# Value projections one visit earlier, into three value buffers in turn

### What is the reference?

```python
h = x @ W1 + b1
h = jnp.swapaxes(h.reshape(B, S, H, 3 * d), 1, 2)
q, k, v = (h[..., :d], h[..., d:2 * d], h[..., 2 * d:])
w = jnp.einsum('bhqd,bhkd->bhqk', q, k) / dk
...
w = jax.nn.softmax(w * mask - (1.0 - mask) * NEG_BIG, axis=-1)
a = jnp.einsum('bhqk,bhkd->bhqd', w, v)
```

### What does the change do?

The values of batch `b` from the third batch on (`b` = 2 to 7) are projected in visit `4b - 4` and no longer in visit `4b - 3`; those of batch 1 stay in visit 1. Their copy out of the bank by ScalarE moves with them. There are three value buffers where there were two, and GpSimd clears the third in visit 3. The wait of the copy for the last reader of its buffer goes to the batch three back.

```diff
--- before.py
+++ after.py
@@ -46,6 +46,7 @@
 
 RSQRT_BITS = float(0x5F3759DF)
 NBUF = 3
+NV = 3
 DV = D + 1
 GP = 2
 DW = GP * DV
@@ -60,6 +61,13 @@
 
 HP = 2
 PRIME_HID, PRIME_Y = 2 * HP, 3
+
+
+def valued_in(s):
+
+    if s == 1:
+        return 1
+    return (s + 4) // 4 if s % 4 == 0 and 4 <= s <= 24 else 0
 
 
 def first_misc(s):
@@ -69,13 +77,13 @@
     if s == 0:
         return [("xT", 2)]
     if s == 4:
-        return [("lgT", 1)]
+        return [("lgT", 1), ("v", 2)]
     if s % 4 == 2 and 2 <= s <= 22:
         return [("q", (s + 6) // 4)]
     if s % 4 == 3 and 3 <= s <= 23:
         return [("k", (s + 5) // 4)] + ([("lg", 0)] if s == 3 else [])
-    if s % 4 == 1 and s <= 25:
-        return [("v", (s + 3) // 4)]
+    if valued_in(s):
+        return [("v", valued_in(s))]
     return []
 
 
@@ -227,14 +235,14 @@
             q_st[i] = sb(f"q_st{i}", [P, NG, S], F32R, attn)
             k_st[i] = sb(f"k_st{i}", [P, NG, S], F32R, attn)
         VB = H // GP * DW
-        v_wide = [sb(f"v_wide{i}", [P, NB * (GP * VB + DW)], F32, attn) for i in range(2)]
+        v_wide = [sb(f"v_wide{i}", [P, NB * (GP * VB + DW)], F32, attn) for i in range(NV)]
 
         def v_rows(i, kb, g, j):
             at0 = kb * (GP * VB + DW) + g % GP * VB + (g // GP * HG + j) * DW
             return v_wide[i][:, at0:at0 + DW]
 
         def v_rows_out(b):
-            return v_wide[b % 2][:].rearrange("p (a r) -> p a r", r=VB + DV)[:, :, 0:VB].rearrange("p a (h c) -> p a h c", c=DW)[:, :, :, 0:D]
+            return v_wide[b % NV][:].rearrange("p (a r) -> p a r", r=VB + DV)[:, :, 0:VB].rearrange("p a (h c) -> p a h c", c=DW)[:, :, :, 0:D]
 
         def v_filled(i):
             return v_wide[i][:].rearrange("p (a r) -> p a r", r=VB + DV)[:, :, 0:VB].rearrange("p a (h c) -> p a h c", c=DW)
@@ -626,6 +634,12 @@
             pool.wait_ge(v_cleared, 2)
             for i in range(2):
                 pool.memset(v_filled(i)[:, :, :, D], 1.0).then_inc(v_cleared, 1)
+
+            def last_values_cleared():
+                pool.memset(v_wide[NV - 1][:], 0.0).then_inc(v_cleared, 1)
+                pool.wait_ge(v_cleared, 5)
+                pool.memset(v_filled(NV - 1)[:, :, :, D], 1.0).then_inc(v_cleared, 1)
+
             pool.iota(expert_no[:], pattern=[[1, NX]], base=0, channel_multiplier=0, allow_small_or_imprecise_dtypes=True)
             pool.iota(nowhere[:], pattern=[[2, 2], [1, 2]], base=0, channel_multiplier=0, allow_small_or_imprecise_dtypes=True)
             pool.iota(block_start[:], pattern=[[BLK, NBLK]], base=0, channel_multiplier=0,
@@ -777,6 +791,8 @@
                     late_scales()
                 if s == 2:
                     normal_rows(EARLY + 2)
+                if s == 3:
+                    last_values_cleared()
                 if s == 5:
                     earlier_tiles()
                 if s == SLOTTED:
@@ -981,7 +997,7 @@
                         src = probs[n % 2][:, 8 + j // 2, j % 2 * w:(j % 2 + 1) * w]
                     else:
                         src = probs_by_block[n % 2][:, 0, j, :]
-                    ins = pe.matmul(dst, v_rows(b % 2, kb, g, j), src, start=(kb == 0 and part.start == 0 and n % GP == 0), stop=(kb == 2), skip_group_check=True)
+                    ins = pe.matmul(dst, v_rows(b % NV, kb, g, j), src, start=(kb == 0 and part.start == 0 and n % GP == 0), stop=(kb == 2), skip_group_check=True)
                 if kb == 2:
                     ins.then_inc(av_full, 1)
 
@@ -1093,8 +1109,8 @@
                     project((s + 5) // 4, 1)
                     if s == 3:
                         logits_by_token(0)
-                if s % 4 == 1 and s <= 25:
-                    project_values((s + 3) // 4)
+                if valued_in(s):
+                    project_values(valued_in(s))
                 if scored:
                     scores(s, (8,))
                 if unit(s, 4):
@@ -1339,8 +1355,10 @@
             def values_out(b):
                 i = ST_NO["v", b]
                 act.wait_ge(st_full, i + 1)
-                if b >= 2:
-                    act.wait_ge(av_full, NG * (b - 1))
+                if b == NV - 1:
+                    act.wait_ge(v_cleared, 2 * NV)
+                if b >= NV:
+                    act.wait_ge(av_full, NG * (b - NV + 1))
                 act.activation(v_rows_out(b), st_banks[:, i % 3, :].rearrange("p (a h d) -> p a h d", h=H // GP, d=D), ACT.Copy).then_inc(st_free, 1)
 
             def router_out(half_of):
@@ -1447,8 +1465,8 @@
                     whole((s + 5) // 4, 1)
                     if s == 3:
                         logits_out(0)
-                if s % 4 == 1 and s <= 25:
-                    values_out((s + 3) // 4)
+                if valued_in(s):
+                    values_out(valued_in(s))
                 exponents(s, (8, 9))
                 if s >= 1 and s % GP == 0:
                     results_out_of(s - 1)
```

### What does the profiler show before the change?

One profiled execution on the slowest core, in us unless ns is written; L12 is line 12 of the kernel. 1 busy time (PEld: TensorE's weight loads), 2 busy tenths in 40 slices (PEclk: granted clock), 3 DMA queues, 4 the chain that ended last, 5 costly groups with the idle time before them and its releaser, 6 DMA issues.

```text
span 492.3 us, 13498 instructions
## 1 busy us (share of the span) xinstructions
PE 478.6 (97%) x4523; PEld 326.8 (66%) x4524; DVE 373.0 (76%) x688; ACT 353.7 (72%) x769; POOL 332.7 (68%) x422
## 2 busy tenths in 40 slices
PE   7999999999999999999999999999999999999995
PEld 3445545454454545555444499999999999877772
DVE  6888789989989989899993376666666666367884
ACT  2578888778768888888888666666666666567662
POOL 6677646534669888898888547777787866774532
PEclk9999999999889999999999999999999999999997
DMA  6547433311203654532211222222222224184652
GB/s 182 182 132 228 187 140 125 112 66 57 97 19 116 212 171 155 143 124 98 63 40 57 64 69 70 80 70 80 70 70 75 70 73 141 39 234 132 191 149 64
DMA packets 55900, 54.68 MB, mean 111 GB/s; under 512 B 8432, under 2 KB 42576, under 8 KB 55600
## 3 DMA queue, kind: packets, MB, share of 16 engines
q1 hardware_dynamic: 50736, 44.12, 29.1%
q0 software_dynamic: 4544, 9.35, 5.7%
q10 hardware_dynamic: 576, 0.62, 0.4%
HBM read 20.77 MB, written 18.68 MB: 80 GB/s over the span
## 4 chain that ended last, share of the span: by engine, by line
PE 81%; ACT 4%; DVE 4%; POOL 4%; issue 2%; DMA 2%; SPq 1%; ACTq 1%; POOLq 0%; DVEq 0%
PE av_bank L984 16%; PE st_banks L957 14%; PE av_bank L1187 11%; PE mx_pair L1172 4%; PE mx_pair L1174 4%; PE mx_pair L1173 4%; ACT probs L1392 2%; DVE neg_max L1731 2%; PE st_banks L1155 2%; PE st_banks L1172 2%; PE mx_pair L931 2%; PE st_banks L1174 2%; PE st_banks L1173 2%; PE mx_pair L994 2%; PE mx_pair L941 2%
## 5 line engine op out<-in xcount | busy, mean ns | idle before, releaser
L1731 DVE TENSOR_REDUCE neg_max<-mx_pair 128x2 fp32r<-128x256 f32 (+3 forms) x256 | 201.2, 818 | 22.0 <-PE mx_pair L941 17.2
L1392 ACT ACTIVATE probs<-st_banks 128x512 f32<-128x512 f32 (+1 forms) x384 | 177.9, 529 | 41.8 <-PE st_banks L957 39.4
L957 PE MATMUL st_banks<-q_st,k_st 32*128 32x384 f32 (+3 forms) x512 | 114.2, 396 | 3.4 <-DMA q_st<-m_sq 1.3
L957 PEld LDWEIGHTS st_banks<-q_st,k_st 32*128 32x128 f32 x512 | 58.7, 184 | 78.3 <-ACT probs L1392 57.5
L798 POOL DMA_INDIRECT y_tok<-y_sb,y_rows x78 | 76.9, 986 | 44.6 <-ACT y_sb L1505 23.5
L984 PE MATMUL av_bank<-probs,v_wide 128*18 128x128 f32 (+2 forms) x1272 | 95.1, 390 | 0.0
L931 PE MATMUL mx_pair<-k_st,q_st 31*128 31x256 f32 (+3 forms) x512 | 89.6, 387 | 0.9 <-DVE neg_max L1731 0.9
L697 POOL DMA_INDIRECT sorted_x<-xn_rows,slot_idx x64 | 63.0, 984 | 13.5 <-issue 12.9
L1187 PE MATMUL av_bank<-edn,hidT 128*128 (+1 forms) x468 | 58.7, 275 | 0.0
L656 POOL TENSOR_SCALAR_AFFINE_SELECT probs<-probs 128x1024 f32<-128x1024 f32 x32 | 34.9, 1092 | 31.0 <-ACT probs L1392 30.7
L1187 PEld LDWEIGHTS av_bank<-edn,hidT 128*128 128x128 f32 (+1 forms) x468 | 55.3, 191 | 0.3 <-issue 0.3
(11 more groups left out here) (228 smaller groups left out, 895.1 us busy)
## 6 DMA issues: line engine op xcount, KB each, us to landing
sorted_x<-zeros SPq DMA_DIRECT2D x13, 387.0 KB, 3.6
xg<-sorted_x SPq DMA_DIRECT2D x39, 129.0 KB
q_st<-q_hi SPq DMA_DIRECT2D x14, 256.0 KB
k_st<-k_hi SPq DMA_DIRECT2D x14, 256.0 KB
picked<-y_tok SPq DMA_DIRECT2D x14, 256.0 KB, 3.9
egu<-in_e_gu SPq DMA_DIRECT2D x2, 1408.0 KB, 7.6
x_all<-in_x SPq DMA_DIRECT2D x8, 256.0 KB, 3.8
q_st<-m_sq SPq DMA_DIRECT2D x128, 2.0 KB
```

The lines of the kernel that those rows point to most:

```text
L957: ins = pe.matmul(st_banks[:, i % 3, lo:lo + w], k_st[buf][32 * j:32 * j + 32, g, kb * P:(kb + 1) * P], q_st[buf][32 * j:32 * j + 32, g, k ...
L1392: act.activation(dst, src, ACT.Exp, scale=SCALE).then_inc(st_free, 1)
L1731: ins = dve.tensor_reduce(neg_max[:, g, 0, h:h + 2, qb], mx_pair[i % 2][:, :, lo:lo + (qb + 1) * P], AX.X, ALU.max, negate=True)
```

### What were the times without the change?

| | before |
|---|---|
| median time of 3 runs | 491.31 us (491.3 to 491.41) |
| the profiled execution's own time | 494.03 us |
| its span | 492.3 us |
| granted TensorE clock, mean | 0.987 |
| PE busy | 478.6 us (97%) |
| VectorE busy | 373.0 us (76%) |
| ScalarE busy | 353.7 us (72%) |
| GpSimd busy | 332.7 us (68%) |

### What was predicted before the run?

VectorE was taken to pace the loop of visits; moved gaps cancel, as do visits 8 and 12, and cheaper transposes save 0.8 us: 491.3 - 0.8 = 490.5, shaded to 490.7 us, range 489.2 to 492.3.

### Did it help?

New time over old: 0.9962, so close to no change.

The changed kernel takes 490.54 us (median of 20 runs, 489.12 to 491.99) against 492.44 us for the kernel before (20 runs, 488.66 to 495.79). The ratio is 0.9962, with a 95% interval of 0.9945 to 0.9979. So it is faster by 1.9 us, or 0.4%, and its times lie much closer together. The fastest runs of the two hardly differ: 489.12 and 488.66 us. The profiled execution of the changed kernel took 489.14 us, its span is 487.4 us.

The account below looks back on a forecast made before the run.

Parts of the forecast that it names:

- VectorE paces the visits and a projection opens a gap of 0.54 us: Loop of visits: VectorE sets the pace; moving the projection removes a 0.54 us gap and costs 0.55 one visit earlier, cancelling.
- the transposes of finished batches cost half once the values are gone, 0.8 us in all: Odd visits rid of values: transposes lose perhaps half their 0.39 us cost, about 0.2 in each of four batches, 0.8 together.
- the clock plays no part: Whole kernel: never stated; the forecast sum has no term for TensorE's granted clock.
- visits 4 and 5 come out even: Visits 4 and 5: nothing expected from moving the projection there.
- the projection in visit 8 costs nothing: Visit 8: routing on VectorE may hide the projection, which gives up to 0.5 us.
- visit 12 pays 0.5 us and visit 13 wins nothing: Visit 13, 11.36 us and held by GpSimd, has its projection free now; visit 12 will pay 0.5, cancelling visit 8's gain.
- The way to the other side: ScalarE's extra copy delays exponents and masks: gap 0.8 us in six visits, transposes no cheaper, about 493.0 us; slower: chance 0.22.

### Why was the prediction right about the time and wrong about the reason?

**The main cause.** The gain of 1.9 us is TensorE's granted clock and not the schedule. Over 84 runs of the kernel before the mean clock was 0.990, and 50 of them were at 0.991 or less; over 32 runs of the changed kernel it was 0.997, and none was. Across the runs of before, 0.001 of mean clock goes with 0.36 us (a straight line through the 84 pairs of time and clock), so the 0.0068 by which the means differ are worth an estimated 2.4 us. The changed schedule takes some of it back. At full clock (runs listed at 1.000) the kernel before took 489.24 us (median of 4 runs) and the changed one 489.61 (of 9); at 0.997 they took 490.09 (of 5) and 490.69 (of 14). 2.4 less 0.4 is 2.0, against 1.9 measured.

**What the move has to do with the clock** is less firmly shown. Three things speak for the projection in an even visit that had none. With unused projections added to visits 8, 12, 16, 20, 24, 26 and 28 of the kernel before, and nothing taken out, the mean clock was 0.997 (12 runs) against 0.990. With the values of batches 2 to 7 taken out, and nothing put in, it was 0.984, and that kernel, with less work, was no faster: 494.08 us against 492.33, a ratio of 1.0036 (0.9994 to 1.0078). And in eleven profiled executions of ten kernels (the changed one was profiled twice) the clock fell eight times in visits 8 to 28, each time in a visit that had no projection in that kernel (8, 12, 16 twice, 17, 20, 24, 26).

Two things limit it. With unused projections in visits 8, 12, 16, 20 and 24 alone, which are the visits that the change fills in this stretch, the mean was 0.992 against 0.989 of before beside it, with single runs of either from 0.981 to 1.000: that putting work in where the change does is enough by itself is not shown. And the change does not make the visits without a projection fewer, it moves them: visits 9, 13, 17, 21 and 25 of the changed kernel have none. They are longer (7.58 us against 6.53) and hold eight transposes of 128x128. In the two profiles of the changed kernel the clock held there. In the kernel without the late values it fell once in such a visit, 17, and in three of the eleven profiles it fell in visit 29, which has transposes and no projection in every kernel here.

**That VectorE paces the visits and a projection opens a gap of 0.54 us** was right: visit 24 went from 6.53 to 7.04 us with a gap of 0.53, visit 25 from 8.08 to 7.58. This cancels, as forecast.

**That the transposes of finished batches cost half once the values are gone, 0.8 us in all**, was the step that failed. The visit after them stayed at 6.78 us (6.77 before), and visit 25 lost 0.50 us, the price of the values and no more. With the transposes alone it is still 0.19 us longer than visit 27, which has no guest. The term measured 0.0: having the visit to themselves did not make them cheaper.

**That the clock plays no part** was not said but taken for granted: the sum has no term for it. It was worth the 2.4 us.

**That visits 4 and 5 come out even** was wrong: together they took 16.48 us instead of 15.85. The router's result comes out ahead of the values there, and VectorE stood idle for 1.53 us in front of one maximum instead of 0.54; with 0.06 us won in visit 6 that is 0.57 us lost. **That the projection in visit 8 costs nothing** was right: visit 8 took 7.07 us in both kernels (not 7.4, as the text on the profile before has it), and visit 9 fell from 8.76 to 8.25. That routing is what hides it was not tested. **That visit 12 pays 0.5 us and visit 13 wins nothing** was right at full clock: 6.91 to 7.40 and 8.98 to 8.92 us, against the kernel with only the third buffer added. But the reason given for visit 13's 11.36 us, that GpSimd holds it, was false: at full clock it takes 8.98 us, of which GpSimd is busy for 7.10 and VectorE for 8.50, and the other 2.4 us were the half clock. Summed, visits 4 to 13 lose 0.5 us and visits 14 to 28 0.1, near the 0.4 us at full clock. With batch 4's values left in visit 13, and all others moved, visit 12 pays nothing, and the four runs at full clock took 488.78 to 488.98 us.

**The way to the other side**, a gap of 0.8 us from ScalarE's extra copy, did not come: the gap is 0.53 us.

So that 490.7 us was close to 490.54 is luck. The sum started from 491.3 us, the median of three runs, where 20 runs of the kernel before gave 492.44, and it took off 0.6 us for a saving that was not there, where 1.9 us came by the clock. Two errors of about 1.2 us cancelled. There was a hint: the profile before showed a mean clock of 0.987 and two eights in the slices where the longest visit lies, and the prediction read the visit's length without its clock.

The Trainium skill, "TensorE: Matmul & The Clock Gate", section "What's actually happening", says that the throttled state is the default and that activity releases it. The runs agree in kind: seven unused projections more went with a mean clock of 0.997 instead of 0.990. The same page of the Trainium skill, section "Part 4: PE-mode transpose", says that a transpose does not count as TensorE being busy in the same way. No run here isolates this: in the kernel with the late values left out the clock fell in a visit with eight transposes and no projection (0.50 from 170 us on), but while TensorE was waiting 1.8 us for a transfer, and in the profiles of the changed kernel it held through five such visits.

**What stays open.** Why an empty visit loses the clock in one execution and not in the next, and what about its work lets it fall, was not isolated: an added projection is both more work and another kind of matmul, and the two were not tried apart. Drops also occur at the start, in visit 29 and in the last 15 us. Whether they are rarer in the changed kernel is not known, for its two profiled executions ran at full clock; 22 of its 32 runs have a clock between 0.994 and 0.997, and where these fell was not recorded.

### What carries over to other kernels?

Where a kernel's times scatter by a per cent and each run has its granted clock beside it, plot one against the other before reading schedules: here runs at full clock differ by 0.4 us between the two kernels, and nearly all the rest is clock. A stage whose TensorE shows as busy, here for 4.92 of 4.94 us, may still lose the clock, so where work can stand in either of two stages and the schedule makes no difference, try both and compare the clocks over many runs: here the move took the mean from 0.990 to 0.997. A visit's length from one profiled execution is worth little before its clock has been looked at. And take the starting time of a sum from more than three runs when single runs spread from 488.66 to 495.79 us.

### What did the runs show of the hardware that had not been expected?

- With only batch 4 moved, the clock fell in visit 16 with TensorE shown as busy for 4.92 of the 4.94 us before. Its matmuls there read 31 or 32 rows of the array or write 18 columns. Each of the seven drops in an empty even visit began 5.0 to 5.8 us after VectorE's mark of the visit, whichever visit it was.
- Leaving six projections out did not make the kernel faster (494.08 against 492.33 us, at a clock of 0.984 instead of 0.990), and adding seven cost nothing that shows in the ratio (1.0006, 0.9973 to 1.0039).
- In the profiled execution of the kernel before, the half clock from 131.7 to 138.5 us cost about 2.4 us in visit 13 alone: 11.36 us against 8.98 at full clock.
